# Attention probabilities turned in 32x32 blocks by VectorE and exchanged through DRAM, in place of transposes on TensorE

### What does this kernel compute?

```python
x = _layernorm(x + _L0_gnn_ref(x, adj, ...))   # attention, masked by adj
x = _layernorm(x + _L1_gnn_ref(x, adj, ...))   # two DiGCN layers
x = _layernorm(x + _L2_gnn_ref(x, adj, adj, ...))   # attention, biased by adj
x = _layernorm(x + _L3_gnn_ref(x, adj, ...))   # two gated graph layers

def _L0_gnn_ref(input_graph, adj, Wq, bq, Wk, bk, Wv, bv, beta):
    q = _split_heads(input_graph @ Wq + bq)
    k = _split_heads(input_graph @ Wk + bk)
    v = _split_heads(input_graph @ Wv + bv)
    scores = einsum('bhqd,bhkd->bhqk', q, k) / sqrt(HD)
    scores = scores + beta * adj[:, None]
    scores = where(adj[:, None] > 0, scores, -9e15)
    probs = softmax(scores, axis=-1)
    out = einsum('bhqk,bhkd->bhqd', probs, v)
    return out.transpose(0, 2, 1, 3).reshape(...)
```

### What does the change do?

For graphs 2 to 15 (from the second pair on) probabilities lie in another order in their tile: 4 blocks of 32 keys, each with the 12 heads. VectorE turns 32x32 blocks in place, four heads at a time; three transfers write them to a DRAM buffer, four read them back, each to 32 partitions, into the tile of the scores, and TensorE takes the heads product from there. The tile of the scores is therefore held until the heads product is done. ScalarE evicts the keys in place of VectorE. All five engines' lists are put in a new order.

```diff
+        self.between = nc.dram_tensor("between_dram", [2, P, KB, H, HD], F32, kind="Internal").ap()
...
+BLOCK_GRAPHS = (2, 3, 4, 5, 6, 7, 8, 9, 10, 11, 12, 13, 14, 15)
...
+def in_kb(tile):
+
+    return tile.rearrange("p h q -> p (h q)").rearrange("p (a h q) -> p a h q", a=KB, h=H)
...
+    def write_probs(k, g, b):
+
+        sp.wait_ge(core.probs_turned, 3 * in_blocks(k, g) + b - 2)
+        four = slice(4 * b, 4 * b + 4)
+        sp.dma_start(core.between[g, :, :, four, :], in_kb(core.probs[:, g, :, :])[:, :, four, :]).then_inc(
+            core.probs_written[g], 16)
+
+    def read_probs(k, g):
+
+        sp.wait_ge(core.probs_written[g], 16 * CH * in_blocks(k, g, 2))
+        moved = in_kb(core.scores[:, g, :, :])
+        for b in range(KB):
+            block = core.between[g, :, b, :, :].rearrange("(a j) h q -> j a h q", a=KB)
+            sp.dma_start(moved[b * HD:(b + 1) * HD, :, :, :], block).then_inc(core.probs_moved[g], 16)
...
     def heads_product(k, g):
...
-        pe.wait_ge(core.pT_ready, 6 * k + 3 * g + 3)
+        if by_blocks(k, g):
+            pe.wait_ge(core.probs_moved[g], 16 * KB * in_blocks(k, g, 2))
+        else:
+            pe.wait_ge(core.pT_ready, 3 * on_pe(k, g))
...
+        turned = in_kb(core.scores[:, g, :, :]) if by_blocks(k, g) else core.probs[:, g, :, :]
...
-                               core.probs[:, g, CH * i + c, :], start=True, stop=True)
+                               turned[:, :, CH * i + c, :] if by_blocks(k, g) else turned[:, CH * i + c, :], start=True,
+                               stop=True)
...
     def exponentials(k, g, b):
...
+            out, src = core.probs[:, g, pos, :], core.scores[:, g, pos, :]
+            if by_blocks(k, g):
+                out, src = in_kb(core.probs[:, g, :, :])[:, :, pos, :], src.rearrange("p (n q) -> p n q", n=KB)
...
-            if k > 0:
+            if k > 0 and by_blocks(k - 1, g):
+                dve.wait_ge(core.pv_done, 2 * (k - 1) + g + 1)
+            elif k > 0:
                 dve.wait_ge(core.probs_ready, 6 * (k - 1) + 3 * g + 3)
...
+    def turn_probs(k, g, b):
+        if k < PAIRS:
+            dve.wait_ge(core.probs_ready, 6 * k + 3 * g + b + 1)
+        else:
+            dve.wait_ge(core.probs_scaled, 6 * (k - PAIRS) + 3 * g + b + 1)
+        four = in_kb(core.probs[:, g, :, :])[:, :, 4 * b:4 * b + 4, :]
+        dve.transpose(four, four).then_inc(core.probs_turned, 1)
```

In the list of the sync engine, which issues all transfers, the new ones stand between the loads of the weights. A part of it:

```diff
+    write_probs(2, 1, 0)
+    write_probs(2, 1, 1)
+    write_probs(2, 1, 2)
     load_matrix(8)
+    read_probs(2, 1)
+    write_probs(3, 0, 0)
+    write_probs(3, 0, 1)
+    write_probs(3, 0, 2)
+    read_probs(3, 0)
+    load_matrix(10)
```

More of the change, by code:

```diff
@@ L402, in place_freed_by, with by_blocks, in_blocks, on_pe @@
     return attend[m - L3_W[0][2]], 4 * pairs
+BLOCK_GRAPHS = (2, 3, 4, 5, 6, 7, 8, 9, 10, 11, 12, 13, 14, 15)
+def by_blocks(k, g):
+    return 2 * k + g in BLOCK_GRAPHS
+def in_blocks(k, g, step=1):
+    return sum(1 for n in range(2 * k + g, -1, -step) if n in BLOCK_GRAPHS)
+def on_pe(k, g):
+    return 2 * k + g + 1 - in_blocks(k, g)
+def in_kb(tile):
+    return tile.rearrange("p h q -> p (h q)").rearrange("p (a h q) -> p a h q", a=KB, h=H)
 def y_place(core, j):
@@ L483, in load_and_store @@
     load_adj(1, 2, 8)
+    load_matrix(4)
+    load_matrix(3)
     load_rows1(0)
     load_rows1(1)
-    load_matrix(3)
-    load_matrix(4)
     load_matrix(5)
+    write_probs(1, 0, 0)
+    write_probs(1, 0, 1)
+    write_probs(1, 0, 2)
+    read_probs(1, 0)
+    write_probs(1, 1, 0)
+    write_probs(1, 1, 1)
+    write_probs(1, 1, 2)
+    load_adjT(0)
     load_v_bias(1)
+    read_probs(1, 1)
     load_o_bias()
-    load_adjT(0)
+    load_matrix(6)
     load_adjT(1)
-    load_matrix(6)
+    write_probs(2, 0, 0)
+    write_probs(2, 0, 1)
+    write_probs(2, 0, 2)
+    read_probs(2, 0)
     load_matrix(7)
+    write_probs(2, 1, 0)
+    write_probs(2, 1, 1)
+    write_probs(2, 1, 2)
     load_matrix(8)
+    read_probs(2, 1)
[4 more added lines that the diff above has]
+    load_matrix(10)
+    write_probs(3, 1, 0)
+    write_probs(3, 1, 1)
+    write_probs(3, 1, 2)
+    read_probs(3, 1)
     load_matrix(9)
-    load_matrix(10)
     load_matrix(11)
+    load_matrix(13)
     load_matrix(12)
-    load_matrix(13)
-    load_matrix(14)
-    load_rows3(0)
+    write_probs(4, 0, 0)
+    write_probs(4, 0, 1)
+    write_probs(4, 0, 2)
+    load_rows3(0)
+    read_probs(4, 0)
+    write_probs(4, 1, 0)
+    write_probs(4, 1, 1)
+    write_probs(4, 1, 2)
+    read_probs(4, 1)
+    load_matrix(14)
+    write_probs(5, 0, 0)
+    write_probs(5, 0, 1)
+    write_probs(5, 0, 2)
+    read_probs(5, 0)
+    write_probs(5, 1, 0)
+    write_probs(5, 1, 1)
+    write_probs(5, 1, 2)
+    read_probs(5, 1)
     load_rows3(1)
     load_matrix(15)
+    write_probs(6, 0, 0)
+    write_probs(6, 0, 1)
+    write_probs(6, 0, 2)
     load_matrix(16)
-    load_matrix(17)
+    read_probs(6, 0)
+    write_probs(6, 1, 0)
+    write_probs(6, 1, 1)
+    write_probs(6, 1, 2)
+    read_probs(6, 1)
+    load_matrix(17)
+    write_probs(7, 0, 0)
+    write_probs(7, 0, 1)
+    write_probs(7, 0, 2)
+    read_probs(7, 0)
+    write_probs(7, 1, 0)
+    write_probs(7, 1, 1)
+    write_probs(7, 1, 2)
+    read_probs(7, 1)
     load_matrix(18)
@@ L1347, in scalar_program @@
     q_out(0, 2)
+    k_out(0, 0)
+    k_out(0, 1)
+    k_out(0, 2)
     exponentials(0, 0, 0)
+    exponentials(0, 0, 1)
+    exponentials(0, 0, 2)
     x_high(1, 0)
     x_high(1, 1)
-    exponentials(0, 0, 1)
-    exponentials(0, 0, 2)
-    exponentials(0, 1, 0)
     probs_out(0, 0, 0)
@@ L1356, in scalar_program @@
     probs_out(0, 0, 2)
-    q_out(1, 0)
-    q_out(1, 1)
+    exponentials(0, 1, 0)
     exponentials(0, 1, 1)
+    exponentials(0, 1, 2)
     heads_copy(0, 0)
-    exponentials(0, 1, 2)
-    q_out(1, 2)
+    split_high(3)
     probs_out(0, 1, 0)
@@ L1365, in scalar_program @@
     probs_out(0, 1, 2)
+    q_out(1, 0)
+    q_out(1, 1)
+    q_out(1, 2)
     heads_copy(0, 1)
+    k_out(1, 0)
+    k_out(1, 1)
+    k_out(1, 2)
     normalise(0)
-    split_high(3)
+    exponentials(1, 0, 0)
+    exponentials(1, 0, 1)
+    exponentials(1, 0, 2)
     x_high(2, 0)
@@ L1372, in scalar_program @@
     split_high(4)
-    exponentials(1, 0, 0)
-    exponentials(1, 0, 1)
-    exponentials(1, 0, 2)
     exponentials(1, 1, 0)
+    k_out(2, 0)
+    k_out(2, 1)
+    k_out(2, 2)
     exponential(0, 0, 0)
+    exponentials(1, 1, 1)
+    exponentials(1, 1, 2)
+    normalise(1)
+    split_high(5)
     q_out(2, 0)
     q_out(2, 1)
-    probs_out(1, 0, 0)
-    normalise(1)
-    probs_out(1, 0, 1)
-    probs_out(1, 0, 2)
-    exponentials(1, 1, 1)
+    heads_copy(1, 0)
     q_out(2, 2)
-    probs_out(1, 1, 0)
@@ L1387, in scalar_program @@
-    probs_out(1, 1, 1)
-    heads_copy(1, 0)
     h_out(0, 0, 1)
-    split_high(5)
+    exponentials(2, 0, 0)
     x_high(3, 0)
     x_high(3, 1)
-    exponentials(1, 1, 2)
-    exponentials(2, 0, 0)
     exponentials(2, 0, 1)
+    exponentials(2, 0, 2)
+    heads_copy(1, 1)
+    k_out(3, 0)
+    k_out(3, 1)
+    k_out(3, 2)
+    exponentials(2, 1, 0)
+    normalise(2)
     q_out(3, 0)
-    probs_out(1, 1, 2)
-    probs_out(2, 0, 0)
     q_out(3, 1)
-    heads_copy(1, 1)
-    exponentials(2, 0, 2)
@@ L1402, in scalar_program @@
-    exponentials(2, 1, 0)
+    h_out(1, 0, 0)
     exponential(0, 0, 1)
-    normalise(2)
-    probs_out(2, 0, 1)
-    h_out(1, 0, 0)
-    probs_out(2, 0, 2)
-    normalise(3)
+    q_out(3, 2)
     exponentials(2, 1, 1)
     exponentials(2, 1, 2)
+    split_high(6)
+    normalise(3)
+    heads_copy(2, 0)
+    relu(0, 0)
     h_out(1, 0, 1)
-    probs_out(2, 1, 0)
-    heads_copy(2, 0)
-    split_high(6)
-    probs_out(2, 1, 1)
+    h_out(0, 1, 0)
+    exponential(1, 0, 0)
+    exponentials(3, 0, 0)
@@ L1435, in scalar_program @@
     exponential(2, 0, 0)
+    relu(0, 1)
+    exponential(0, 1, 0)
+    h_out(0, 1, 1)
+    heads_copy(3, 0)
     normalise(5)
-    exponential(0, 1, 0)
+    exponential(0, 1, 1)
+    normalise(6)
     h_out(2, 0, 1)
-    heads_copy(3, 0)
-    normalise(6)
-    exponential(0, 1, 1)
+    exponential(2, 0, 1)
+    relu(1, 0)
     h_out(3, 0, 0)
-    relu(1, 0)
+    exponentials(3, 1, 0)
     h_out(1, 1, 0)
-    exponentials(3, 1, 0)
-    exponential(2, 0, 1)
-    probs_out(3, 1, 0)
     exponentials(3, 1, 1)
@@ L1516, in scalar_program @@
     exponentials(5, 1, 1)
+    exponentials(5, 1, 2)
+    normalise(16)
+    k_out(6, 0)
+    k_out(6, 1)
+    normalise(17)
+    split_high(13)
+    k_out(6, 2)
     q_out(6, 0)
+    split_high(14)
     q_out(6, 1)
-    exponentials(5, 1, 2)
-    probs_out(5, 0, 0)
-    probs_out(5, 0, 1)
-    probs_out(5, 0, 2)
-    normalise(16)
-    normalise(17)
-    out_high(5, 0)
-    q_out(6, 2)
     h_high3(4, 0, 0)
     h_high3(4, 0, 1)
-    split_high(14)
-    probs_out(5, 1, 0)
-    probs_out(5, 1, 1)
-    probs_out(5, 1, 2)
-    exponentials(6, 0, 0)
+    q_out(6, 2)
+    out_high(5, 0)
     x_high(7, 0)
     x_high(7, 1)
```

(266 more changed lines are left out.)

1220 lines of the change are left out of this document (565 added, 655 removed).

### What does the profiler show before the change?

The page is one execution under the profiler, slowest core; times in us unless marked ns, Lnnn a source line. Parts: engine busy times, 40 slices in busy tenths (PEclk is TensorE's granted clock), DMA queues, the critical chain, the costliest instruction groups (busy, mean ns, idle before and its releaser), DMA issues. The chain is left out here.

```text
span 407.4 us, 9388 instructions; the slowest of 8 cores (403.3 to 407.4 us)
## 1 busy us (share of the span) xinstructions
PE 388.0 (95%) x3192; PEld 358.7 (88%) x3192; DVE 290.7 (71%) x1069; ACT 232.3 (57%) x721; POOL 201.4 (49%) x303
## 2 busy tenths in 40 slices
PE   7899999999999999999999999999999999999980
PEld 7889998889998899899988899998999999999860
DVE  0564768558678768887999888968764746467786
ACT  1568986785722734231728888858774353444452
POOL 2400250741355644756476673360873462476786
PEclk9899999999999999999999999999999999999996
DMA  5991034002200000401006112112000000000012
GB/s 153 269 241 51 2 90 147 7 1 60 87 30 2 3 0 2 116 2 58 2 2 117 21 42 83 37 59 60 2 2 2 3 10 2 14 2 18 4 55 82
DMA packets 15215, 19.74 MB, mean 48 GB/s; under 512 B 1344, under 2 KB 15168, under 8 KB 15168
## 3 DMA queue, kind: packets, MB, share of 16 engines
q1 hardware_dynamic: 14736, 19.14, 17.0%
q10 hardware_dynamic: 432, 0.00, 0.1%
HBM read 17.57 MB, written 1.57 MB: 47 GB/s over the span
## 5 line engine op out<-in xcount | busy, mean ns | idle before, releaser
L1216 ACT ACTIVATE probs<-scores,neg_max 128x128 f32<-128x128 f32 x192 | 74.4, 393 | 13.0 <-DVE neg_max L1754 12.6
L103 PE MATMUL psum<-high,hT_low 128*128 128x384 f32 x192 | 69.8, 364 | 0.0
L104 PE MATMUL psum<-low,hT_high 128*128 128x384 f32 x192 | 64.9, 338 | 0.0
L105 PE MATMUL psum<-high,hT_high 128*128 128x384 f32 x192 | 64.8, 337 | 0.0
L1754 DVE CUSTOM_DVE_ANT_0 scores<-psum,edge_bias 128x128 f32<-128x128 f32 x192 | 43.0, 285 | 7.5 <-issue 4.3
L103 PE MATMUL psum<-xT_high,low 128*128 128x256 f32 x144 | 42.9, 298 | 2.1 <-DVE low L1698 1.7
L103 PE MATMUL psum<-hT_high,low 128*128 128x256 f32 x144 | 41.8, 290 | 0.6 <-DVE hT_low L1928 0.6
L2764 POOL TENSOR_TENSOR z<-z,gain 128x384 f32<-128x384 f32 x28 | 28.6, 1023 | 26.7 <-DVE z L1922 17.2
L105 PE MATMUL psum<-xT_high,high 128*128 128x256 f32 x144 | 40.9, 284 | 0.0
L1247 ACT ACTIVATE x<-y,y_shift,y_rstd 128x384 f32<-128x384 f32 x30 | 21.1, 705 | 34.8 <-POOL y_shift L2737 34.6
L104 PE MATMUL psum<-xT_low,high 128*128 128x256 f32 x144 | 40.9, 284 | 0.0
(11 more groups left out here) (151 smaller groups left out, 1116.5 us busy)
## 6 DMA issues: line engine op xcount, KB each, us to landing
out_dram<-x SPq DMA_DIRECT2D x8, 192.0 KB, 1.9
x<-in_x_dram SPq DMA_DIRECT2D x1, 1152.0 KB, 14.2
raw<-in_L_gnn_WlT_dram SPq DMA_DIRECT2D x2, 576.0 KB, 8.1
raw<-in_L_gnn_WsT_dram SPq DMA_DIRECT2D x2, 576.0 KB, 6.1
raw<-in_L_gnn_WrT_dram SPq DMA_DIRECT2D x2, 576.0 KB, 5.4
raw<-in_L_gnn_W_leftT_dram SPq DMA_DIRECT2D x2, 576.0 KB, 4.5
raw<-in_L_gnn_W_rightT_dram SPq DMA_DIRECT2D x2, 576.0 KB, 5.2
raw<-in_L_gnn_W_linT_dram SPq DMA_DIRECT2D x2, 576.0 KB, 4.6
```

Of the source, the lines that this page charges most:

```text
L103: pe.matmul(out, sl, mh, start=(i == 0), stop=False)
L104: pe.matmul(out, sh, ml, start=False, stop=False)
L105: last = pe.matmul(out, sh, mh, start=False, stop=(i == n - 1))
L1216: ins = act.activation(core.probs[:, g, pos, :], core.scores[:, g, pos, :], ACT.Exp, scale=-1.0, bias=core.neg_max[:, g, pos:pos + 1], acc ...
```

### How long did it take before?

| what | before |
|---|---|
| time, median of 3 runs | 408.5 us |
| the profiled execution's own time | 409.13 us |
| its span on the slowest core | 407.4 us |
| spans of the 8 cores | 403.3 to 407.4 us |
| granted clock of the 8 cores | 0.986 to 0.990 |
| TensorE (matmul) busy | 388.0 us, 95% |
| VectorE busy | 290.7 us, 71% |
| ScalarE busy | 232.3 us, 57% |
| GpSimd busy | 201.4 us, 49% |
| DMA | 15,215 packets, 19.74 MB |

### What was predicted before the run?

The prediction took TensorE as the bound from 200 to 300 us: 408.5 us, less 23 us for removed transposes, plus 11 us lost to VectorE's load and new waits, gave 396.5 us, range 387 to 411 us.

### What happened to the run time?

Slower: a run takes 0.85% more time than it did.

| what | before | after |
|---|---|---|
| median, us | 407.79 | 411.28 |
| ratio to before, 95% interval | | 1.0085, 1.006 to 1.011 |
| the profiled execution's own time, us | 409.13 | 408.69 |
| its span on the slowest core, us | 407.4 | 406.6 |
| granted clock of the 8 cores | 0.986 to 0.990 | 0.975 to 0.983 |

The kernel became 0.85% slower, 3.5 us. The execution that was profiled is the fastest of the kernel after, 2.6 us under its median, so its rows show less of the loss than the median holds: costs are taken from the ratios, and the rows are read for where TensorE waits.

What follows compares the result with a forecast made beforehand.

Steps and rivals of the forecast that it cites:

- the size of the gain: On TensorE, removing 168 of 192 transposes of probabilities gains 23.0 us, as all 192 keep it busy for 26.3 us.
- TensorE's work is the time: From 200 to 300 us TensorE is the bound, busy 98.61 of 100 us, so the gain is its removed work.
- The deduction of 11 us: A third to a half of the 23 us gain is lost to VectorE's load from 200 to 300 us and new waits.
- put at 0.6 us each: On VectorE, 42 added turns of 512 elements a partition take 0.6 us each, 25 us, less 10 us of keys.
- it places enough work ahead of the heads product: Between scores and heads product lie some 15 us of latency; the new order places about that much TensorE work there.
- The exchange was put at 6 to 7 us after the last turn: After the turn, before the heads product: a write of about 2 to 3 us and four reads of about 4 us.
- the bandwidth is enough: The exchange moves 22 MB more in some 28,700 packets; the engines' share stays under one half, so only latency is in question.
- The strongest way to the other side: Transfers queue behind weight loads or for issue; TensorE idles 2 us at 14 graphs, 28 us, about 414 us; no separate chance.

### Why was the prediction wrong?

The prediction was 396.5 us, from 387 to 411 us, and the kernel took 411.28 us against 407.79 us, 0.85% slower. The main cause: removing the transposes is worth 7.1 us at the end and not 23.0 us, and the new order of the lists (6.8 us) and TensorE's wait for the exchange through DRAM (4.6 us) cost more than that together. By parts, each the difference of two measured kernels, in an order in which they add up:

| part | change of the ratio | us |
|---|---|---|
| 168 transposes and their evictions left out of the kernel before | -1.73% | -7.1 |
| keys evicted by ScalarE | -0.47% | -1.9 |
| new order of the lists, with the new layout of the probabilities | +1.67% | +6.8 |
| turns on VectorE | +0.26% | +1.1 |
| 98 transfers | +1.12% | +4.6 |
| sum | +0.85% | +3.5 |

The second and the fourth lie within the intervals of the runs that they come from, the third has some 2 us to either side, and in another order the shares would differ: turns left out while the transfers stay bring 3.1 us.

- The step that failed first is the size of the gain, 168 transposes at 26.3 us for 192, so 23.0 us. That row is the time in which at least one of them was in flight, and it counts the overlap with the next matmul. With the transposes left out TensorE had 15.5 us less busy time. The trace of before had shown it: 12 transposes in a row began 1.23 us ahead of the next matmul, 0.10 us each, which makes 17 us for 168.
- The step that failed worst is that TensorE's work is the time, because it was busy for 98.61 of 100 us where the change acts. With the transposes left out and nothing else, 15.5 us of work went and 7.1 us of time. The rest turned into TensorE's idle time, about 29 us where there had been 19.4 us, in many waits of 0.4 to 2.5 us for results of VectorE and ScalarE. That the transposes had covered these waits, and that they are latency from engine to engine, is argued and not shown; the one rival tried, that VectorE's load is behind them, got no support: with 11.8 us less work on VectorE from 200 to 290 us the transposes were worth the same.
- The deduction of 11 us for VectorE's load and new waits was the right kind and less than half the size: 26.5 us lie between a gain of 23.0 us and a loss of 3.5 us. VectorE's load, which it named first, proved small: its turns cost 1.1 us with no transfers, 3.1 us with them. They were put at 0.6 us each and took 0.70 us. Where they cost, the trace shows it as a place in the list: with the transfers left out VectorE began to free a bank 2.7 us after it could, two turns of 0.7 us among the work it did first.
- The new order was not priced. The forecast took from it only that it places enough work ahead of the heads product. At the same work it costs 6.8 us. In the second attention it puts the scores of a graph directly behind the heads product that still holds one of their banks of PSUM, where the old order had two groups of matmuls between them; with the exchange left out TensorE waits up to 4.0 us there. It also puts an output projection directly behind the scores that hold its bank, another 1.7 us. In the kernel after, the granted clock falls to a mean of 0.83 over the 20 us with these waits. A part of the loss is elsewhere: at the same work, TensorE is idle for 11.0 us of the first 100 us in the new order and for 6.8 us in the old one (slowest cores). No run moved one of these places alone, so how the 6.8 us divide stays open.
- The exchange was put at 6 to 7 us after the last turn. For a graph whose product waited it took 11.2 us: 2.6 us for the write, as forecast, and 8.6 us for four reads that were put at 4 us. That the bandwidth is enough held: with all traffic kept and no wait of TensorE for it the kernel took 405.6 us, as without any transfer (406.8 us).
- The strongest way to the other side, that transfers queue behind the loads of the weights and TensorE idles, was the right mechanism at six times the size: 2 us at each of 14 graphs, 28 us, against 4.6 us measured. A core's heads products waited 0.8 to 6.3 us in all, at two to five graphs. Loads may play a part: on the slowest core the four reads of the three graphs whose product waited took 8.2 to 10.6 us, with loads of weights issued close to them, against 5.3 to 6.2 us where no load was near. But other graphs with a load near took 5.8 to 7.3 us, and no run moved the loads, so this stays open. The 414 us of this rival lie near the measured 411.28 us by luck: the sum leaves out the forecast's own deduction of 11 us, with which it is 424.5 us, and most of the loss came from terms that it does not hold.

### What carries over to other kernels?

Price removed matmuls by the distance between their starts, not by the busy time of their group; and when an engine is 99% busy in a fixed order, leave the work out in a run before believing its price, since the next dependency may stand a few hundred nanoseconds behind. A round trip through DRAM cost its latency and not its bytes here, with the queue busy 41.3% of the engines' time, so it pays only where the order has that much other work that doesn't touch the same buffers or banks; look also at which loads are issued just ahead of it. Look in the list for calls that stand directly behind another one that fills their bank: the wait is then the whole chain that frees it. When a change brings a new order with it, run the new order with the feature's cost taken out: here that showed 6.8 us, as much as the feature itself (5.7 us for turns and transfers).

### What was not expected of the hardware?

- A DMA share of 0.58 to 0.71 with 146 to 150 GB/s on each of eight cores, from 250 to 300 us, left the time unchanged where TensorE did not wait for it (405.6 us with the transfers, 406.8 us without).
- In the kernel after, a wait of 1.7 us, and then waits of 2.0 and 1.3 us, were each followed by a stretch in which a 384-column matmul started every 0.32 us instead of every 0.18 us, though no single wait was longer than 2.0 us; the kernel before, with 0.7 us of idle time from 200 to 250 us, kept the full clock.
- Four reads of 192 KB issued behind three loads of 192 KB landed 7.6 to 9.2 us after their issue; four such reads with no load beside them took 2.9 to 4.9 us.
